# Powered attention, recurrence and ternary FFN as one program; expert mask by transfers; self-attention values reordered

**Trace summary.** One profiled execution on the slowest core, in us unless ns is written; L12 is line 12 of the kernel. 1 busy time (PEld: TensorE's weight loads), 2 busy tenths in 40 slices (PEclk: granted clock), 3 DMA queues, 4 the chain that ended last, 5 costly groups with the idle time before them and its releaser, 6 DMA issues. The chain is left out here.

```text
span 2391.2 us, 29901 instructions
## 1 busy us (share of the span) xinstructions
PE 2105.7 (88%) x11242; PEld 1650.7 (69%) x11264; DVE 1099.8 (46%) x1871; ACT 809.4 (34%) x1656; POOL 479.2 (20%) x381
## 2 busy tenths in 40 slices
PE   8999999999999986999959999995897888149997
PEld 6888888888888875778837777774675666125554
DVE  2332223333333325777654312222658768736664
ACT  4324333433343324222224222221534434145342
POOL 3001100300030002121012222222122624523333
PEclk9999999999999997999979999997899998569998
DMA  4011002000200003000032100001201101061101
GB/s 176 26 54 60 18 18 88 18 18 18 88 18 20 33 2 121 36 1 35 18 106 88 71 18 35 0 36 76 106 1 36 38 34 54 18 246 53 53 35 53
DMA packets 22142, 120.93 MB, mean 51 GB/s; under 512 B 3120, under 2 KB 3120, under 8 KB 9392
## 3 DMA queue, kind: packets, MB, share of 16 engines
q1 hardware_dynamic: 22064, 119.88, 13.3%
HBM read 103.09 MB, written 16.78 MB: 50 GB/s over the span
## 5 line engine op out<-in xcount | busy, mean ns | idle before, releaser
L217 DVE COPY a_kT<-a_ring 128x512 f32<-128x512 f32 x64 | 44.3, 692 | 374.1 <-PE a_ring L62 374.1
L60 PE MATMUL a_ring<-a_xT_h,a_w_h 128*128 128x512 f32 x512 | 208.0, 406 | 0.0
L147 POOL TENSOR_TENSOR a_w_l<-a_w_raw,a_w_h 128x512 fp32r<-128x512 f32 x64 | 80.1, 1308 | 606.9 <-ACT a_w_h L160 606.9
L62 PE MATMUL a_ring<-a_xT_h,a_w_l 128*128 128x512 f32 x512 | 200.4, 391 | 0.0
L61 PE MATMUL a_ring<-a_xT_l,a_w_h 128*128 128x512 f32 x512 | 199.9, 390 | 0.0
L1026 DVE TENSOR_TENSOR c_act_m<-c_act_f,c_bank 128x512 f32<-128x512 f32 x64 | 44.0, 688 | 247.5 <-ACT c_act_f L923 247.0
L878 POOL TENSOR_TENSOR c_act_l<-c_act_m,c_act_h 128x512 fp32r<-128x512 f32 x64 | 83.0, 1296 | 312.3 <-ACT c_act_h L925 312.3
L171 ACT ACTIVATE a_probs<-a_ps_s,a_negmax 128x128 f32<-128x128 f32 x256 | 90.7, 367 | 155.8 <-DVE a_negmax L224 155.8
L1853 POOL TENSOR_TENSOR f_prod_l<-f_prod,f_prod_h 128x512 fp32r<-128x512 f32 x64 | 83.0, 1297 | 170.1 <-ACT f_prod_h L1891 170.1
L923 ACT ACTIVATE c_act_f<-c_bank 128x512 f32<-128x512 f32 x64 | 38.2, 597 | 226.3 <-PE c_bank L62 226.3
L2068 PE MATMUL f_ps_y<-f_down,f_prod_h 128*128 128x512 f32 x256 | 109.4, 427 | 5.5 <-POOL f_prod_l L1853 5.5
(11 more groups left out here) (334 smaller groups left out, 5230.4 us busy)
## 6 DMA issues: line engine op xcount, KB each, us to landing
a_xT_raw<-in_xT_dram SPq DMA_DIRECT2D x17, 1024.0 KB, 4.9
a_w_raw<-in_w_attn_dram SPq DMA_DIRECT2D x16, 1024.0 KB, 9.5
f_w_raw<-in_w_ternary_dram SPq DMA_DIRECT2D x12, 1024.0 KB, 8.4
c_res<-in_w_ffn_dram SPq DMA_DIRECT2D x32, 256.0 KB, 3.2
acc<-in_x_dram SPq DMA_DIRECT2D x1, 4096.0 KB, 21.9
b_c_raw<-in_ctxT_dram SPq DMA_DIRECT2D x4, 1024.0 KB, 6.6
x_dram<-acc SPq DMA_DIRECT2D x4, 1024.0 KB, 4.1
c_xs<-x_dram SPq DMA_DIRECT2D x4, 1024.0 KB, 5.7
```

The lines of the kernel that those rows point to most:

```text
L60: nc.tensor.matmul(out, st_h, mv_h, start=first, stop=False)
L62: return nc.tensor.matmul(out, st_l, mv_h, start=False, stop=last)
L147: gps.tensor_tensor(w_l[:, c, kt], w_raw[:, c, kt * D:(kt + 1) * D], w_h[:, c, kt].bitcast(F32), ALU.subtract).then_inc(w_split, 1)
L217: dve.tensor_copy(kT[:, j % 2], ring[2 * (j % 2) + 1][:]).then_inc(k_ready, 1)
```

**Starting point.**

- time, median of 3: 2392.74 us (2390.8 to 2394.55)
- the profiled execution: 2392.94 us, span 2391.2 us
- TensorE matmul busy: 2105.7 us, 88%
- VectorE busy: 1099.8 us, 46%
- ScalarE busy: 809.4 us, 34%
- GpSimd busy: 479.2 us, 20%
- mean granted clock of TensorE: 0.95

**Task.**

```python
x = _layernorm(x + _L0_attn_ref(x, ...))        # softmax attention, 16 heads of 128
x = _layernorm(x + _L0_xattn_ref(x, ctx, ...))  # linear cross attention
x = _layernorm(x + _L0_ffn_ref(x, ...))         # 16 expert blocks, 4 taken for each token
x = _layernorm(x + _L1_attn_ref(x, ...))        # powered attention
x = _layernorm(x + _L1_xattn_ref(16, 128, 512, w, u, x, ctx))   # recurrence
x = _layernorm(x + _L1_ffn_ref(x, ...))         # ternary FFN
```

```python
# _L0_ffn_ref: h of all blocks, masked by the top 4 of a softmax
mask = mask.at[jnp.arange(n)[:, None], idx].set(1.0)
h = jnp.einsum('nf,ibf->nib', xf, W1b)
h = jax.nn.gelu(h, approximate=False) * mask[:, :, None]
y = jnp.einsum('nib,fib->nf', h, W2b)
# _L1_attn_ref: q, k are normalised by head
attn = jnp.einsum('bqhd,bkhd->bhqk', q, k) ** 2
o = jnp.einsum('bhqk,bkhd->bqhd', jnp.where(mask, attn, 0.0), v) / (z + EPS)
# _L1_xattn_ref, one step over time
y = (A * p + E * vt) / (A * q + E)
# _L1_ffn_ref
xq = activation_quant(rms_norm(x))
p = jax.nn.silu(ternary_matmul(xq, W_g)) * ternary_matmul(xq, W_u)
return ternary_matmul(p, W_d)
```

**Change tried.** The last value tile of self-attention is projected later in the round, and the first loads come in pieces. The mask of the expert FFN is spread over partitions by a store and broadcast loads. Powered attention, recurrence and ternary FFN become one program: the first tokens are normalised and quantised in the last attention round, the 64 ternary steps begin between the last two output projections, and the recurrence of the last group is laid out over these steps. Rows of the output are normalised on ScalarE, and those of the last group on VectorE and ScalarE.

Self-attention: the loads of the first tokens and of the value weights come in four pieces each, ScalarE rounds them piece by piece, and the projection of the fourth value tile moves behind the first key projection.

```diff
@@ -99,6 +99,7 @@
...
-            for c in range(4):
+            def wv_pieces(g, kt):
+                sp.dma_start(w_raw[:, V, kt * D:(kt + 1) * D], w_dram[g, V, :, kt * D:(kt + 1) * D]).then_inc(wv_piece[kt], 16)
+            for kt in range(KT):
+                sp.dma_start(xT_raw[:, kt], xT_dram[0, :, kt]).then_inc(xT_piece[kt], 16)
+                wv_pieces(0, kt)
+            for c in (Q, K, O):
                 sp.dma_start(w_raw[:, c], w_dram[0, c]).then_inc(w_loaded[c], 16)
             sp.dma_start(acc[:], x_dram).then_inc(x_loaded, 16)
...
@@ -149,15 +159,26 @@
         @block.scalar
         def _(act):
-            act.wait_ge(xT_loaded, 16)
+            def w_high_piece(c, kt):
+                act.activation(w_h[:, c, kt], w_raw[:, c, kt * D:(kt + 1) * D], ACT.Copy).then_inc(w_high, 1)
+            def wv_high(g):
+                for kt in range(KT):
+                    act.wait_ge(wv_piece[kt], g * 16 + 16)
+                    w_high_piece(V, kt)
             for kt in range(KT):
+                act.wait_ge(xT_piece[kt], 16)
                 act.activation(xT_h[:, kt], xT_raw[:, kt], ACT.Copy).then_inc(xT_high, 1)
-            with act.Fori(0, GROUPS) as g:
-                for c, (freed, per) in enumerate(((v_done, 16), (q_done, 16), (k_done, 16), (out_done, 16))):
+                act.wait_ge(wv_piece[kt], 16)
+                w_high_piece(V, kt)
...
@@ -181,10 +202,14 @@
...
-                    for i in range(TB):
+                    def v_evac(i):
                         act.wait_ge(v_done, s * TB + i + 2)
                         act.activation(v[:, i], ring[i][:], ACT.Copy).then_inc(v_ready, 1)
+                    for i in range(TB - 1):
+                        v_evac(i)
                     q_evac(0)
+                    v_evac(TB - 1)
                     exps(0)
                     for j in range(1, HG):
                         q_evac(j)
...
@@ -299,18 +331,21 @@
                             if j == HG - 1:
                                 last.then_inc(out_done, 1)
-                    for i in range(TB):
-                        for kt in range(KT):
-                            if i == 0:
-                                pe.wait_ge(xT_split, s * KT + kt + 1)
-                                pe.wait_ge(w_split, g * 4 * KT + kt + 1)
-                            if kt == 0:
-                                pe.wait_ge(added, s * TB + i + 1)
-                            c = slice(i * P, (i + 1) * P)
-                            last = split3(nc, ring[i][:], xT_h[:, kt, c], xT_l[:, kt, c],
-                                          w_h[:, V, kt], w_l[:, V, kt], kt == 0, kt == KT - 1)
-                        last.then_inc(v_done, 1)
+                    def values(i, kt):
+                        if i == 0:
+                            pe.wait_ge(xT_split, s * KT + kt + 1)
+                            pe.wait_ge(w_split, g * 4 * KT + kt + 1)
+                        if kt == 0:
+                            pe.wait_ge(added, s * TB + i + 1)
+                        c = slice(i * P, (i + 1) * P)
+                        last = split3(nc, ring[i][:], xT_h[:, kt, c], xT_l[:, kt, c],
+                                      w_h[:, V, kt], w_l[:, V, kt], kt == 0, kt == KT - 1)
+                        if kt == KT - 1:
+                            last.then_inc(v_done, 1)
+                    for kt in range(KT):
+                        for i in range(TB - 1):
+                            values(i, kt)
                     for j in range(HG):
                         if j == 0:
                             pe.wait_ge(w_split, g * 4 * KT + 2 * KT)
@@ -331,6 +366,9 @@
                         project(K, j, range(KT // 2, KT), ring[2 * (j % 2) + 1], k_done)
                         if j:
                             weighted(j - 1)
+                        else:
+                            for kt in range(KT):
+                                values(TB - 1, kt)
                         scores(j)
                     out_proj(0, range(TB))
```

```diff
@@ -799,26 +837,29 @@
         br = sb("c_br", [NB, 1])
         logitT = sb("c_logitT", [NB, TOK])
         ident, identb = sb("c_ident", [P, P]), sb("c_identb", [P, P], BF16)
-        pick = sb("c_pick", [NB, NB, P], BF16)
+        QUARTER = NB // 4
+        mask_rows = sb("c_mask_rows", [P, 2, QUARTER, TOK], BF16)
+        mask_dram = nc.dram_tensor("c_mask_dram", (NB, TOK), BF16, kind="Internal").ap()
         shifted, prob = sb("c_shifted", [P, TB, NB]), sb("c_prob", [P, TB, NB])
         rmax, rsum, rinv = sb("c_rmax", [P, TB]), sb("c_rsum", [P, TB]), sb("c_rinv", [P, TB])
         top8, above, n_above = sb("c_top8", [P, TB, 8]), sb("c_above", [P, TB, NB]), sb("c_n_above", [P, TB])
...
@@ -916,6 +962,8 @@
             logit_bias(0)
             exps(0)
             w_highs(range(4, FIRST_PIECES))
+            store_mask(0)
+            load_mask(0, 0)
             def body(t, first, more):
...
@@ -923,6 +971,12 @@
                     act.activation(act_f[:, i % 2], bank[4 + i % 2][:], ACT.Gelu).then_inc(gelu_ready, 1)
                     act.wait_ge(masked_ready, t * NB + i + 1)
                     act.activation(act_h[:, i % 2], act_m[:, i % 2], ACT.Copy).then_inc(act_high, 1)
+                    if i % QUARTER == 0 and i + QUARTER < NB:
+                        load_mask(t, i // QUARTER + 1)
+                    if more and i == STORE_AT:
+                        store_mask(t + 1)
+                    if more and i == STORE_AT + 1:
+                        load_mask(t + 1, 0)
                     if first:
                         w_highs(pieces_at(i))
...
@@ -1020,10 +1075,11 @@
             def body(t, first, more):
                 for i in range(NB):
                     dve.wait_ge(gelu_ready, t * NB + i + 1)
-                    dve.wait_ge(b_done, t * NB + i + 1)
+                    if i % QUARTER == 0:
+                        dve.wait_ge(mask_loaded, t * 64 + i // QUARTER * 16 + 16)
                     if not first or i >= 2:
                         dve.wait_ge(act_split, t * NB + i - 1)
-                    dve.tensor_tensor(act_m[:, i % 2], act_f[:, i % 2], bank[6][:], ALU.mult).then_inc(masked_ready, 1)
+                    dve.tensor_tensor(act_m[:, i % 2], act_f[:, i % 2], mask_rows[:, i // QUARTER % 2, i % QUARTER], ALU.mult).then_inc(masked_ready, 1)
                     if first:
                         w_lows(pieces_at(i))
                     if not first and i == 0:
...
@@ -1074,7 +1132,6 @@
                 last.then_inc(maskT_done, 1)
             pe.wait_ge(ident_ready, 2)
-            pe.wait_ge(pick_ready, 3)
             pe.wait_ge(identb_ready, 1)
             pe.wait_ge(wr_split, 1)
             for kt in range(KT):
...
@@ -1110,12 +1167,6 @@
                     last.then_inc(h_done, 1)
                     if first and i == 0:
                         mask_transposes(0)
-                    if i == 0:
-                        pe.wait_ge(maskT_ready, t + 1)
-                    if not first or i:
-                        pe.wait_ge(masked_ready, t * NB + i)
-                    pe.sem_inc(pe_waited, 1)
-                    nc.tensor.matmul(bank[6][:], pick[:, i], maskT[:, par], start=True, stop=True).then_inc(b_done, 1)
                 for i in range(NB):
```

Hunks of the new program on one core, by engine. The waits that later places need, the loads of raw weights, and the repeated bodies are cut. First the tiles that lie over dead ones, the slots of the shared bank, the two raw chunks:

```diff
@@ -1175,6 +1235,31 @@
         entry, entry_v = sb("d_entry", [P, 2, TB, EXT]), sb("d_entry_v", [P, 2, TB, EXT])
         p_ext, q_ext = sb("d_p_ext", [P, TB, EXT]), sb("d_q_ext", [P, TB, EXT])
         den, den_inv, zT, vT = (sb("d_den", [P, KT, TB, P]), sb("d_den_inv", [P, 2, TB, P]), sb("d_zT", [P, KT, TB, P]), sb("d_vT", [P, KT, TB, P]))
...
+        raw = [over(f"f_raw{i}", xT_at + i * PART, [P, KT, D], F32)[:] for i in range(2)]
+        gate_up = [over(f"f_gate_up{i}", at, [P, 2, KT, D], BF16)
+                   for i, at in enumerate((w_h_at + Q * PART, w_l_at + V * PART, w_h_at + K * PART, w_l_at + Q * PART))]
+        down = [over(f"f_down{i}", at, [P, 4, D], F32R)
+                for i, at in enumerate((w_h_at + V * PART, w_l_at + K * PART, w_h_at + O * PART, w_l_at + O * PART))]
...
+        slots = {3: [("zn", 2, 0), ("zn", 2, 1)], 4: [("zn", 2, 2), ("zn", 2, 3)], 10: [("kx", 3, 0), ("kx", 3, 1)],
+                 16: [("kx", 3, 2), ("kx", 3, 3)], 33: [("zn", 3, 0), ("zn", 3, 1)], 35: [("zn", 3, 2), ("zn", 3, 3)]}
+        for t in range(1, TG):
+            for k in range(TURNS):
+                slots[t * NB - TURNS + k] = [("ft", t, k)]
...
+            def raw_chunk(n):
+                if n < 2:
+                    sp.wait_ge(S["k_ready"], TG * KT)
+                else:
+                    sp.wait_ge(F["w_signs"], n - 1)
+                sp.dma_start(raw[n % 2], wt_dram[n]).then_inc(raw_loaded[n % 2], 16)
```

ScalarE, in the last attention round and in the 64 ternary steps:

```diff
+                    if not more and m == 3:
+                        for k in range(TURNS):
+                            evacuate(0, k)
+                        signs(0)
...
+            for n in range(TG * NB):
+                gates(n)
```

(214 more changed lines are left out.)

690 lines of the change are left out of this document (295 added, 395 removed).

**After the run.** New time over old: 0.9694, so faster.

The kernel takes 2320.7 us (median of 4, 2315.93 to 2321.71) against 2393.39 us before: ratio 0.9694, 95% interval 0.9677 to 0.9711, 72.7 us less. The forecast was 2296 us. The profiled execution has a span of 2318.4 us against 2391.2 us.

A forecast was written before the change was run, and what follows sets the result against it. TensorE was taken to set the pace nearly everywhere, with gains where it waits: self-attention -17 us, expert FFN -20 us, join -65 us. The sum, -102 us from 2392.74, was shaded to 2296 us, range 2266 to 2334 us.

The forecast's parts named there:

- Self-attention: Self-attention: late value tile fills the wait for keys (14.0 us), loading in pieces starts earlier; about -17 us.
- The 4 us from loading in pieces: Start of self-attention: loading in pieces should start the program some 4 us earlier, within the -17 us.
- Expert FFN: Expert FFN: 64 mask matmuls leave TensorE, about -26 us, against +6 us for the first mask; net -20 us.
- the first mask's way over DRAM: Expert FFN: the first mask goes out to DRAM and back before the first product, about +6 us.
- The stretch with little work for TensorE at the join: Last output projection to first ternary matmul: 98 us go, since hidden tiles follow the projection at once.
- The last attention round: Last attention round: normalising, quantising and turning the first tokens there, with VectorE also busy, costs about +12 us.
- The ternary steps: First 43 of 64 ternary steps: last recurrence, about 48 us on VectorE, moves in; 25 us added.
- in-order waits: Loaded ternary steps: reason given for adding 25 us, with VectorE already busy 75.40 of 100.00 us.
- The two raw weight buffers in place of four: Ternary steps: fewer raw weight buffers, their cost taken as within the 25 us added there.
- The last stretch and the start of the powered stage: Split tail and earlier start of the powered stage, at the join: together about 4 us gained.
- The join as a whole: Powered attention, recurrence and ternary FFN as one program: 98 us gone, three costs back, 4 us more gained; net -65 us.
- The rival outcome: Loaded ternary steps: each of 43 pays some 3 us of chain, 129 us not 25, near 2400 us; slower 0.04.

**Why the prediction was right in direction, and short in one term.**

The forecast was 2296 us, 97 us less; measured were 2320.7 us, 72.7 us less. The direction and the range held. The main cause of the gain: the 99.7 us between the last attention projection and the ternary steps, of which TensorE was busy for 17.2 us, are down to 0.2 us, 25.2 us went out of the expert FFN and the way into the next stage, and 14.2 us out of self-attention. The gain is smaller than forecast because the ternary steps took 46.5 us more for the work moved into them (290.7 against 244.2 us), of which 15.3 us went when the order of small instructions on GpSimd was changed, more than any other single edit to the steps took away.

- Self-attention, forecast -17 us, measured -14.2 us. The late value tile removed the 14.0 us of waits for the keys. The 4 us from loading in pieces did not come: the first matmul starts at 8.11 in place of 10.32 us, but TensorE's waits for split weights add up to 11.1 us, against 10.3 us before. What the first piece gained, three later waits took back.
- Expert FFN, forecast -20 us as -26 us for 64 mask matmuls and +6 us for the first mask's way over DRAM. From the first hidden product to the last product back it went from 1645.26 - 1244.35 = 400.9 us to 1607.66 - 1227.73 = 379.9 us, -21.0 us. TensorE's waits for masked products rose from 0.9 to 9.1 us, 8.4 us of it in the one for the first mask; without them the 64 steps lost some 29 us, 0.46 us each. Both terms were about right.
- The stretch with little work for TensorE at the join, forecast -98 us, measured -99.5 us.
- The last attention round, forecast +12 us for quantising the first tokens on VectorE, measured +14.9 us. The reason was only partly right: with that work cut to a sixteenth of its columns the round lost 5.0 us, and the kernel took 2316.8 us. TensorE itself is busy 5.0 us longer in the round (88.1 against 83.1 us); the other 5 us are open.
- The ternary steps, forecast +25 us, measured +46.5 us. This is the term that failed. It was sized by how busy VectorE would be, with "in-order waits" as a lump, and had nothing for TensorE: neither for its added work nor for its clock. VectorE was busy for 73% of the loaded steps (2010 to 2215 us), so busy time did not set their pace alone. In these steps TensorE idled 27.0 us longer than before and was busy 19.5 us longer. With its granted clock at 1.2 GHz for 20.5 us of the steps, none of it before, some 9.5 of these 19.5 us are the clock (an estimate from the matmuls' distances at the two levels, 0.43 and 0.23 us). The clock fell in or just behind five of TensorE's waits, and these waits were paid for twice. The two raw weight buffers in place of four cost nothing that shows: no wait of TensorE names the signs of the weights. 15.3 us came from an order: VectorE's row normalisations stood in the very step in which GpSimd took their power, behind a low part that waits, by way of ScalarE, for VectorE's product of that step. With the power moved ahead of the low part on GpSimd, and nothing else, the kernel took 2302.6 us, 18.1 us less than with the change as made, and the waits for powers from 2010 to 2215 us fell from 20.2 to 0.8 us. With VectorE's added work cut to a sixteenth of its columns, and the order left, it took 2307.5 us.
- Of the 31.2 us that remain once the order is mended, ScalarE's exponentials and logarithms for the recurrence, with six table loads of 1.28 us, are 8.5 us by the trace (with copies in their place the kernel took 2297.4 us), VectorE's load is 10.4 us (with its added work on a sixteenth of the columns as well as the power moved, 2294.3 us). Some 6 of the 8.5 us are TensorE's clock, which stayed up with the copies (0.9 us of the steps at 1.2 GHz in place of 13.7); this too is an estimate from the two distances. If the two add, which no run tried, 12.3 us are left. TensorE's 48 more turnings in the steps (17.7 us busy with the power moved, against 9.2 before) are a likely part of them, but no run took them out, and the one PSUM bank that all of them share was not tried either.
- The last stretch and the start of the powered stage, forecast -4 us together: the start of the stage gave 3.0 us (its first turning comes 20.2 us after the last expert product in place of 23.2 us), but the stretch after the last product back is 3.1 us longer (19.1 against 16.0 us), so nothing came of it.

The join as a whole, forecast at -65 us, is worth 38.6 us: with the two separate programs put back and the other changes kept, the kernel took 2359.3 us. The rival outcome, in which every loaded step pays a whole chain through three engines, was right in kind at seven steps, not at 43. A link one step apart is enough: the one normalisation on VectorE whose power was taken a step ahead waited for nothing.

The Trainium skill, in "ScalarE: Activation LUTs", section "What ACT_TABLE_LOAD costs", states about 1283 ns for a load and about 1380 ns of drain with it. The trace agrees on the load, 1.28 us; here no drain shows: with the power moved, the load at 2054.02 starts where the copy at 2053.37, 0.63 us long, ends, and the exponential follows at 2055.31.

**What to carry to other kernels.**

When work is moved into the idle share of a pipelined loop, busy shares tell only whether it fits. For each moved piece, list what it waits for on the other engines, and look in which step, and behind what, that stands in their order: a result that is taken in the step in which it is used, behind work that depends on the user's own step, stops the user for the whole way round. Give such small links a step of distance, or put them at the head of the other engine's step. And look at the granted clock of the stretch behind each longer wait of TensorE: here a wait also cost time after it had ended.

**What the runs showed of the hardware.**

A normalisation of four row tiles on VectorE takes 1.91 us with GpSimd idle (2018.33 after the change), and 2.87 us where GpSimd's low part runs from 2019.21 on (2018.42, with the power moved ahead of the low part). One of the four tiles, begun at 2019.3, took 1.50 us there, the other three 0.54 us each. The Trainium skill, in "SBUF — State Buffer", section "SBUF: two separate sides", says that the two engines share a port pair, which one of them holds for a whole instruction while the other blocks, if VectorE's operation runs in a two-port mode or reads two inputs from SBUF. The two rows fit that, though no run here shows whether this operation is such a one; the low part grew from 1.27 to 1.34 us.

The granted clock of TensorE in the ternary steps stayed at 2.4 GHz before, where TensorE never idled longer than 1.2 us at a time. After the change it was at 1.2 GHz for 20.5 us, in five stretches that begin in or just behind idle stretches of 2.0 to 3.5 us. It did not fall behind every such stretch (2.6 us before 2022.09 and 2.1 us before 2096.47 left it up); what decides is not shown.

The powered stage between its first and last turning took 259.5 us before, 262.3 us after, and 263.1 us with the two separate programs put back, where its code was that of before. The waits of TensorE that the trace names add up to less in the two longer ones (67.7, 62.7 and 63.6 us); what grew is its busy time at 1.2 GHz (some 23, 34 and 42 us). Why the clock was low at other places was not looked for.
